# Score operands built on the chip, one weight matrix quantised by GpSimd, and no barrier at the second norm

**Profile.** One profiled execution on the slowest core, in us unless ns is written; L12 is line 12 of the kernel. 1 busy time (PEld: TensorE's weight loads), 2 busy tenths in 40 slices (PEclk: granted clock), 3 DMA queues, 4 the chain that ended last, 5 costly groups with the idle time before them and its releaser, 6 DMA issues. The chain is left out here.

```text
span 721.1 us, 11535 instructions; the slowest of 8 cores (712.1 to 721.1 us)
## 1 busy us (share of the span) xinstructions
PE 570.5 (79%) x4397; PEld 355.6 (49%) x4397; DVE 506.6 (70%) x744; ACT 339.0 (47%) x446; POOL 295.8 (41%) x223
## 2 busy tenths in 40 slices
PE   0599889999999999945899888770690627869996
PEld 0477436777777777712455444440470314434443
DVE  5599873799987878712599788863897656867413
ACT  1543335889777767600345444452501311145772
POOL 0344272633465641016158999963348311100000
PEclk9879989999999999978899999965596677989998
DMA  8495064999999999349035554532961571010000
GB/s 238 154 280 193 2 187 119 302 298 329 315 321 317 328 322 335 125 102 265 3 113 179 160 159 154 161 127 55 318 240 39 77 82 27 1 62 2 3 2 31
DMA packets 47598, 117.66 MB, mean 163 GB/s; under 512 B 8219, under 2 KB 11931, under 8 KB 43152
## 3 DMA queue, kind: packets, MB, share of 16 engines
q1 hardware_dynamic: 38576, 91.21, 41.6%
q0 software_dynamic: 8960, 25.63, 11.7%
HBM read 99.56 MB, written 20.48 MB: 166 GB/s over the span
## 5 line engine op out<-in xcount | busy, mean ns | idle before, releaser
L661 POOL DMA_INDIRECT ex_xg<-rows_scratch,m_tokens x64 | 97.5, 1524 | 100.6 <-PE bank L812 78.5
L751 DVE SCALAR_TENSOR_TENSOR ex_wl<-m_ex_stage,ex_wh 128x2048 f16<-128x2048 f32 x32 | 73.5, 2296 | 20.6 <-ACT ex_wh L682 12.1
L62 PE MATMUL bank<-ex_xT,ex_wh 128*128 128x256 f16 x256 | 69.8, 273 | 0.0
L63 PE MATMUL bank<-ex_xT,ex_wl 128*128 128x256 f16 x256 | 69.8, 273 | 0.0
L61 PE MATMUL bank<-ex_xT,ex_wh 128*128 128x256 f16 x256 | 69.8, 273 | 0.0
L996 POOL DMA_INDIRECT la_parts<-y_scratch,m_slots x48 | 60.0, 1249 | 14.0 <-issue 13.3
L682 ACT ACTIVATE ex_wh<-m_ex_stage 128x2048 f16<-128x2048 f32 x32 | 60.9, 1902 | 4.1 <-PEq L230 4.1
L1658 DVE TENSOR_REDUCE m_mx<-bank 128x1 f32<-128x512 f32 (+2 forms) x96 | 48.1, 551 | 16.7 <-PE bank L1760 13.4
L61 PE MATMUL bank<-m_la_parts,m_xhl 128*128 128x512 f16 x96 | 38.4, 400 | 17.3 <-POOL la_v L1025 10.0
L1635 ACT ACTIVATE m_stage<-bank 128x1024 f32<-128x1024 f32 (+3 forms) x64 | 40.9, 649 | 22.1 <-PE bank L1779 14.8
L61 PE MATMUL bank<-ex_wh,ex_hh 128*128 128x512 f16 x128 | 48.5, 379 | 0.0
(11 more groups left out here) (285 smaller groups left out, 1543.5 us busy)
## 6 DMA issues: line engine op xcount, KB each, us to landing
m_ex_stage<-in_WE SPq DMA_DIRECT2D x34, 1024.0 KB
y_scratch<-ex_y SPq DMA_DIRECT2D x32, 512.0 KB
m_x<-in_x SPq DMA_DIRECT2D x16, 256.0 KB, 3.9
la_side<-in_w1T SPq DMA_DIRECT2D x8, 512.0 KB, 6.2
la_side<-in_w2T SPq DMA_DIRECT2D x8, 512.0 KB, 6.3
m_stage<-in_w1T SPq DMA_DIRECT2D x4, 1024.0 KB, 13.7
m_stage<-in_w2T SPq DMA_DIRECT2D x4, 1024.0 KB, 15.0
rows_scratch<-ln_xt SPq DMA_DIRECT2D x8, 256.0 KB, 2.2
```

Source lines behind the costliest of these rows:

```text
L62: pe.matmul(out, w_hi, x_lo, start=False, stop=False, **kw)
L63: return pe.matmul(out, w_lo, x_hi, start=False, stop=stop, **kw)
L661: pool.indirect_dma_start(xg[:, t % XR, :], None, m.rows_dram, bass.IndirectOffsetOnAxis(ap=m.tokens[:, at:at + 1], axis=0), **bound).then ...
L751: dve.scalar_tensor_tensor(wl[:, i % WR, :], stage[:, i % SR, :], WS, wh[:, i % WR, :], ALU.mult, ALU.subtract).then_inc(w_lo, 1)
```

**Old kernel.**

| what | value |
|---|---|
| time, median of 3 (lowest to highest) | 727.41 us (726.23 to 727.45) |
| profiled execution | 722.92 us, span of the slowest core 721.1 us |
| spans of the 8 cores | 712.1 to 721.1 us, mean granted clock 0.896 to 0.914 |
| linear attention ends, second norm begins | 493.8 us, 499.5 us |
| second norm to end of `project_qkv` | 499.5 to 560.7 us |
| `attention_and_ffn` begins; its feed-forward sum is taken | 563.3 us; 640.4 us |
| PE busy in 580 to 600 us | 3.96 of 20 us |
| DVE, a piece quantised (two operations) | 1.60 + 2.76 us on average |
| the 96 reductions of the maxima | 48.1 us, 0.55 us each |
| one step of the feed-forward network alone (573 to 583 us) | 1.9 us |

**Computes.**

```python
x = L0_attn_x                                   # (2, 1024, 512)
xn = _layernorm(x)
s = _L0_attn_ref(xn, ...)                       # linear attention, state summed over chunks of 64
g = _silu(_L0_ffn_ref(xn, ...))                 # 32 experts, 6 per token, and a shared one
x = x + s * g
xn = _layernorm(x)
# second layer, attention: 32 heads of 16, 8 key/value heads, rope, causal
q, k, v = heads(xn @ wq.T), heads(xn @ wk.T), heads(xn @ wv.T)
q, k = _apply_rope(q, cos, sin), _apply_rope(k, cos, sin)
attn = softmax(q @ k^T / sqrt(16) + mask)
s = (attn @ v) @ wo.T
# second layer, feed-forward with ternary weights
scale = mean(abs(w)); w_q = sign(w) * (abs(w) >= 0.7 * scale)     # w1 (2048, 512) and w2 (512, 2048)
g = _silu(gelu(xn @ w1_q.T + b1) @ w2_q.T + b2)
x = x + s * g
```

**Change tried.** In the linear attention the last experts' sum (`combine`) moves ahead of the second state of the last block, and the low parts and the sums into x of the last steps go from GpSimd to VectorE. The clearing of semaphores and the barrier ahead of the second norm are gone. In `project_qkv` the rotated parts stay on the chip: matmuls with 0/1 matrices (`picks`) put them on their partitions in PSUM, and ScalarE and VectorE copy them to `qs` and `ks`; the keys' halves are projected a second time with the halves swapped. The values are projected in steps 2 and 5 of the feed-forward network. GpSimd quantises w2 in pieces of 128x512, eight in `project_qkv` and eight in the steps `DOWN_AT`; VectorE quantises w1. The stage for the ternary weights is a ring of four pieces, so the last four are loaded in `attention_and_ffn`. The 48 early maxima lie in steps 1 to 12. The core of the diff:

```diff
 def load_ternary(sp, m, n):
     k, w = divmod(n, 2)
-    sp.dma_start(m.stage[w][:, k], m.ternary[w * PIECES + k]).then_inc(m.staged[n], 16)
+    if n >= STAGE_RING:
+        if w:
+            sp.wait_ge(m.down_quantised, DC * (k - STAGE_RING // 2 + 1))
+        else:
+            sp.wait_ge(m.up_quantised, k - STAGE_RING // 2 + 1)
+    sp.dma_start(m.stage[:, n % STAGE_RING], m.ternary[w * PIECES + k]).then_inc(m.staged[n], 16)
...
+                for table, name in ((m.cos1, "cos1"), (m.sin1, "sin1"), (m.cosq, "cosq"), (m.sinq, "sinq"),
+                                    (m.k_units, "k_units")):
+                    sp.dma_start(table[:, :], m.d[name]).then_inc(m.angles_loaded, 16)
+                load_ternary(sp, m, 0)
+                sp.dma_start(m.picks[:, :, :], m.d["picks"]).then_inc(m.picks_loaded, 16)
+                for n in range(1, STAGE_RING):
                     load_ternary(sp, m, n)
...
+            nc.clear_and_free_semaphores(m.past)
...
-            low(NB - 1)
             silu_of(NB - 1)
-            add_x(NB - 2)
-            add_x(NB - 1)
...
+            def low(j):
+                dve.wait_ge(ao_hi, j + 1)
+                dve.tensor_tensor(aol[:, j % 2], ag[:, :, :], aoh[:, j % 2], ALU.subtract).then_inc(ao_lo, 1)
+            def add_x(j):
+                dve.wait_ge(o_biased, j + 1)
+                dve.wait_ge(silu_done, j + 1)
+                dve.tensor_tensor(s[:, j % 2, :], s[:, j % 2, :], silu[:, j % 2, :], ALU.mult).then_inc(o_gated, 1)
+                dve.wait_ge(o_gated, j + 1)
+                dve.wait_ge(m.x_loaded[j], 32)
+                dve.wait_ge(x_added, j)
+                dve.tensor_tensor(m.x[:, j, :], m.x[:, j, :], s[:, j % 2, :], ALU.add).then_inc(x_added, 1)
...
+                if j + 1 == NB:
+                    combine(j)
...
+                    low(j)
+                else:
+                    combine(j)
                 if j >= 3:
                     moments_of(j - 3)
+            add_x(NB - 2)
+            moments_of(NB - 3)
             dve.wait_ge(side_used, SIDES)
             dve.tensor_reduce(m.magnitude[:, :], sums[:, :, :], AX.X, ALU.add)
             bias_o(NB - 1)
-            moments_of(NB - 3)
+            add_x(NB - 1)
...
+def quantise_down(pool, m, n):
+    k, c = divmod(n, DC)
+    to = m.w2[:, n, :]
+    weight = m.stage[:, (2 * k + 1) % STAGE_RING, c]
+    above = m.above[:, n % 2, :]
+    pool.wait_ge(m.staged[2 * k + 1], 16)
+    pool.tensor_scalar(to, weight, m.thr[:, 1, 1:2], None, ALU.is_le)
+    pool.tensor_scalar(above, weight, m.thr[:, 0, 1:2], None, ALU.is_ge).then_inc(m.below[1], 1)
+    pool.wait_ge(m.below[1], n + 1)
+    ins = pool.tensor_tensor(to, above, to, ALU.subtract)
+    ins.then_inc(m.down_quantised, 1)
...
+    for g in range(HALF_G):
+        at = g % 2 * ROWS + STACK
+        sp.dma_start(m.qs[at:at + 2, h * HALF_G + g].rearrange("p r h q -> p r (h q)"),
+                     m.m_dram[h].rearrange("a (r g) n -> g a r n", g=HALF_G)[g]).then_inc(m.max_loaded[h], 16)
...
-            for n in range(STAGED_FIRST, 2 * PIECES):
-                load_ternary(sp, m, n)
-            for n, (kind, i) in enumerate(units):
-                rows, cols = size(n)
-                sp.wait_ge(lo_done, n + 1)
-                dst = m.k_dram[:, :, :, i * TT:(i + 1) * TT] if kind == "k" else m.q_dram[:, :, i * P:(i + 1) * P]
-                sp.dma_start(dst.rearrange("a b p n -> p a b n"), pr[0:rows, n % 2, :, :, 0:cols]).then_inc(stored[n % 2], 16)
-            for s in stored:
-                sp.wait_ge(s, UN // 2 * 16)
...
+                act.activation(half[:, n, 0, :], rot[:, n % 2, :], ACT.Copy).then_inc(hi_done, 1)
+            for n in range(KP):
+                act.wait_ge(picked, n + 1)
+                act.activation(k_kept_at(n), m.bank[:, n % RING, :], ACT.Identity, bias=m.k_units[:, 0:1]).then_inc(k_kept, 1)
+            act.wait_ge(zeroed, 2)
+            for n in range(2 * QB):
+                act.wait_ge(picked, KP + n + 1)
+                act.activation(q_kept_at(n, 0), q_picked(n, 0), ACT.Copy).then_inc(q_kept[0], 1)
...
+                if n < K_UNITS:
+                    tok = slice(n * TT, (n + 1) * TT)
+                    dve.tensor_tensor(x1[:, b, :], m.bank[:, 2 * n, :], m.cos1[:, tok], ALU.mult)
+                    dve.tensor_tensor(x2[:, b, :], m.bank[:, 2 * n + 1, :], m.sin1[:, tok], ALU.mult).then_inc(mults, 1)
+                    dve.wait_ge(mults, n + 1)
+                    dve.tensor_tensor(rot[:, b, :], x1[:, b, :], x2[:, b, :], ALU.add).then_inc(turned, 1)
+                else:
+                    at = m.bank[:, 2 + n, :].rearrange("p (a t) -> p a t", a=2)
+                    two = lambda x: x[:, b, :].rearrange("p (a t) -> p a t", a=2)
+                    every = lambda x: x[:, :].unsqueeze(1).broadcast_to([P, 2, QN])
+                    dve.tensor_tensor(two(x1), at, every(m.cosq), ALU.mult)
+                    dve.tensor_tensor(two(x2), at, every(m.sinq), ALU.mult).then_inc(mults, 1)
+                    dve.wait_ge(mults, n + 1)
+                    dve.wait_ge(lo_done, n - 1)
+                    dve.tensor_tensor(two(rot)[:, 0], two(x1)[:, 0], two(x2)[:, 1], ALU.subtract)
+                    dve.tensor_tensor(two(rot)[:, 1], two(x1)[:, 1], two(x2)[:, 0], ALU.add).then_inc(turned, 1)
+            def low(n):
+                dve.wait_ge(hi_done, n + 1)
+                dve.tensor_tensor(half[:, n, 1, :], rot[:, n % 2, :], half[:, n, 0, :], ALU.subtract).then_inc(lo_done, 1)
...
                 turn(n)
-            for n in range(UN + 1, EARLY):
-                quantise(dve, m, n)
+                low(n)
+            dve.wait_ge(zeroed, 2)
+            for n in range(2 * QB):
+                dve.wait_ge(picked, KP + n + 1)
+                dve.tensor_copy(q_kept_at(n, 1), q_picked(n, 1)).then_inc(q_kept[1], 1)
         @block.gpsimd
         def _(pool):
-            for n in range(UN):
-                rows, cols = size(n)
-                b = n % 2
-                pool.wait_ge(mults, n + 1)
-                if n >= 2:
-                    pool.wait_ge(lo_done, n - 1)
-                x = lambda i: t1[0:rows, b, i, 0:cols]
-                pool.tensor_tensor(ev[0:rows, b, 0, 0:cols], x(0), x(1), ALU.subtract)
-                pool.tensor_tensor(ev[0:rows, b, 1, 0:cols], x(2), x(3), ALU.add).then_inc(turned, 1)
-                pool.wait_ge(turned, n + 1)
-                pool.wait_ge(hi_done, n + 1)
-                if n >= 2:
-                    pool.wait_ge(stored[b], n // 2 * 16)
-                pool.tensor_tensor(pr[0:rows, b, 1, :, 0:cols], ev[0:rows, b, :, 0:cols], pr[0:rows, b, 0, :, 0:cols],
-                                   ALU.subtract).then_inc(lo_done, 1)
+            q = m.qs[:, :, :, :, :].rearrange("p (g b) r h q -> p b g (r h q)", b=2)
+            for b in range(2):
+                pool.memset(q[(1 - b) * ROWS:(2 - b) * ROWS, b], 0.0).then_inc(zeroed, 1)
+            pool.wait_ge(zeroed, 2)
+            for n in range(2 * DC):
+                quantise_down(pool, m, n)
...
+            def pick_k(n):
+                u, pair = divmod(n, PAIRS)
+                pe.wait_ge(lo_done, u + 1)
+                free_after(pe, n)
+                for a in range(2):
+                    mm = pe.matmul(m.bank[:, n % RING, :], m.picks[:, 2 * pair + a, :], half[:, u, a, :],
+                                   start=(a == 0), stop=(a == 1))
+                mm.then_inc(picked, 1)
...
-    ALONE, JOINED_AT, HANDED_AT = 6, 8, 13
+    JOINED_AT, HANDED_AT = 1, 13
+    QUANTISED_AT = (0, 3, 7)
+    DOWN_AT = (0, 1, 3, 4, 6, 7, 9, 10)
+    VALUES_AT = (2, 5)
...
-            flat = lambda x: x.rearrange("p h n -> p (h n)")
             sp.dma_start(b1[:, :], m.d["b1T"]).then_inc(loaded, 16)
-            sp.dma_start(flat(ks[STACK:ROWS]), m.d["units"].partition_broadcast(HD)).then_inc(m.rows_set, 16)
-            sp.dma_start(flat(qs[STACK:ROWS]), m.d["zeros"].partition_broadcast(HD)).then_inc(m.rows_set, 16)
-            for slot, (qp, kp) in enumerate(SLOTS):
-                for i in range(2):
-                    at = slot * HD + i * HH
-                    sp.dma_start(ks[at:at + HH], m.k_dram[kp, i].rearrange("(h i) n -> i h n", i=HH)).then_inc(q_loaded, 16)
-                    sp.dma_start(qs[at:at + HH], m.q_dram[qp, i].rearrange("(h i) n -> i h n", i=HH)).then_inc(q_loaded, 16)
-            sp.dma_start(far[:, :, :], m.d["far"]).then_inc(q_loaded, 16)
+            sp.dma_start(far[:, :, :], m.d["far"]).then_inc(far_loaded, 16)
             sp.dma_start(b2[:, :], m.d["b2"].partition_broadcast(P)).then_inc(b2_loaded, 16)
+            load_ternary(sp, m, STAGE_RING)
             for r in range(NB):
                 for i in range(2):
                     at = (r % 4) * QT + i * OWN
                     sp.dma_start(m.x_own[at:at + OWN, r // 4, :], m.x[i * CHUNK:i * CHUNK + OWN, r, :]
                                  ).then_inc(m.own_loaded, 16)
```

(169 more changed lines are left out.)

139 lines of the change are left out of this document (52 added, 87 removed).

**Forecast.** It took no engine to be full, with hand-overs between the stages setting the end. Savings of 7 us (seam), 15 (projection) and 10 (feed-forward) sum to 32 us, giving 695 us, 8 times in 10 between 685 and 705 us.

**Effect.** Slower: a run takes 1.2% more time than it did.

The changed kernel takes 736.61 us (732.80 to 737.11, four runs) where the kernel before takes 727.43 us: the ratio is 1.0119, with a 95% interval of 1.0084 to 1.0154. It is slower by 9 us. The profiled execution took 736.61 us, its slowest core 734.8 us.

The account below looks back on a forecast made before the run.

Parts of the forecast that it names:

- The barrier: Between linear attention and second norm: without the barrier, 1 us is left of the 5.68 us gap.
- The end of the linear attention: Last sums on VectorE and the experts' sum moved ahead take about 2 us off the end of the linear attention.
- the danger: End of the linear attention: the experts' sum moved ahead may delay the last state; no size given.
- The projection: `project_qkv`: GpSimd ends near 547 us, saving 15 us, taking in the values moved out.
- the price of GpSimd's quantising and clearing: Projection: 8 pieces of 3 operations at about 1.16 us, 28 us, after 3 to 4 us of clearing.
- the rest of the chain: Projection: VectorE quantises one piece only, and the turns and picks should end near 545 us.
- The feed-forward stage: Feed-forward stage, 77 us before: falls to 68 us, 9 to 10 us less.
- The wait for the stacked rows: Feed-forward stage: about 16 us of waiting for the stacked rows goes, with the copies.
- this head: Feed-forward start: a w2 piece loaded after 16 small loads lets steps 1 and on start about 15 us in.
- The pace of the steps: Feed-forward steps 1 to 12: about 3.5 us each, bound by reductions, quantising and the values' matmuls; 42 us.
- The rival: Projection and feed-forward: GpSimd's quantising costs 8 us a piece, not 3.5, sets both stages; about 750 us; chance of slower 0.04.

**Why the prediction was wrong.**

It forecast 695 us, in a range of 685 to 705, and was sure by 95% of a faster kernel; 736.6 us and slower came out. **The main cause is that GpSimd was given the quantising of w2, and above all a piece of it to finish in step 0 of the feed-forward network, for which it waited 14.3 us while TensorE stood idle for 15.3.** With w2 quantised by VectorE instead, in larger pieces and with none in steps 0 and 1, the changed kernel took 711.3 us, 1.8% under the kernel before (ratio 0.9816) where the changed one is 1.2% over it: 3.0%, or 22 us. By the lengths of the stages 18.9 us of the gain lie in the feed-forward stage, nearly all ahead of its step 2, and 5.5 us in the projection. How much of it GpSimd would keep with its pieces in later steps wasn't tried. A second, smaller cause is the experts' sum ahead of the last state, 5 us. With w2 on VectorE and the sum back behind the gate the kernel took 702.3 us in the one execution that can be compared. That this lies in the forecast range is in part luck: there the low half of step 1 came 5 us into the feed-forward stage, where the forecast had put 15, while steps 1 to 12 took 51 us where it had put 42.

Point by point:

- **The barrier (5 us forecast, of 5.7 us between the blocks).** Right. From the last sum into x to the first instruction of the norm went 5.7 us before and 0.3 us after.
- **The end of the linear attention (2 us less forecast).** Wrong, 5 us more. The text named the danger, that the sum might delay the last state, and put no number on it. The sum can't start before its gathered rows are there: VectorE waited 5.07 us for them and then added for 5.79 us, and the last state began 12 us behind the first one instead of 2.9. With the sum put back behind the gate, the last block of the linear attention fell from 27.4 to 22.5 us. That is the length it had before the change too (22.4 us), so moving the last low part and sums from GpSimd to VectorE, for which 2 us was counted, brought nothing.
- **The projection (15 us less forecast).** Wrong, 0.8 us less, from 46.1 to 45.3. The step that failed is the price of GpSimd's quantising and clearing, 28 us and 3 to 4 us. Three operations of 1.16 us were counted for a piece, after a subtraction seen on that engine. The comparison with a threshold costs 1.57 us undisturbed, so a piece costs 1.57 + 1.57 + 1.15 = 4.3 us, and up to 7.0 us while VectorE quantises beside it. The eight pieces took 37.5 us and the clearing 7.1 us, 13 us more than counted. GpSimd ended at 564.2 us, 7.8 us after the last picked part had been copied. The second step that failed is the rest of the chain, the turns, picks and copies: the forecast had them end at 545 us, 28 us after the first low part of the weights, and on the profiled core they took 37.4 us from there (519.0 to 556.4). With VectorE quantising they took 34 to 37 us and the stage 39.8, as VectorE still quantised a piece for 3.8 us behind the last copy. So even there only 6.3 of the 15 us came. What in the chain was counted too short wasn't tried alone.
- **The feed-forward stage (10 us less forecast).** Wrong, 12.5 us more, 89.7 instead of 77.2 us. The wait for the stacked rows did go, as forecast. In its place came a wait that the prediction had seen: it let step 1 start 15 us into the block, as the first piece to be quantised there stands behind 16 small loads. On the profiled core GpSimd started on that piece only 19.3 us into the block, and needed 4.3 us for it. The low half of step 1 stood in line behind this piece and came at 23.5 us. The forecast was 15 us for this head, 42 for steps 1 to 12 and 11 for the last three; by the low halves of steps 1 and 13 the profiled core took 23.5, 53 and 14 us. Moving the load ahead of the small ones cut the wait only from 14.3 to 8.35 us, and the stage by 5.4 us, since that load, issued right behind another of 1 MB, landed only after 11.5 us. Without a piece in step 0, the low half of step 2 came 8.0 us into the block instead of 28.5, and the stage took 70.8 us.
- **The pace of the steps (3.5 us forecast).** Too low. From the low half of step 2 to that of step 13 the changed kernel took 48 us, 4.4 us for a step, and the kernel with VectorE's quantising just as much. TensorE was busy for 37 and 39 of these 48 us, which alone is 3.4 to 3.5 us a step; the forecast was made of reductions, quantising and matmuls and has no term for its waits on other engines. In the changed kernel it waited 7.2 us for GpSimd's low halves and 3.8 us for VectorE's reductions, and with w2 on VectorE 9.3 us for the reductions. Neither wait was removed alone.
- **The rival.** The text's way to a slower kernel was GpSimd's quantising at 8 us a piece, setting the length of both stages, with 750 us. It named the right engine and came out half: the pieces cost 4.3 to 7.0 us and GpSimd did end the projection last, at 564.2 us where the rival had 584. The 86 us or more that it gave the feed-forward stage were met (89.7) by another way, the wait for one piece, so that agreement is luck. Its chance of 0.04 was far too low, since the price of the new operation rested on a row of another operation.

The Trainium skill, page "GPSIMD Engine Reference", section "Engine selection", puts elementwise work on VectorE, and GpSimd at about twice its time for two inputs; of one input it says "1-input is roughly line-rate". For two inputs, a GpSimd subtraction of 128x512 from float32 to float16 took 1.16 us in the kernel before and VectorE's 0.69 us in the changed one, 1.7 times, near that rule. For one input the trace doesn't agree: the comparison of 128x512 took 1.57 us on GpSimd, and VectorE's of 128x2048 took 1.28 us when undisturbed, 0.32 us for as much data, so the ratio is 4.9. Here the measurement decides.

The same page, section "Specifications", says that GpSimd shares its interfaces to the on-chip memory with VectorE and contends there with some of VectorE's instructions, those with two inputs from that memory among them. The trace agrees: the comparison took 1.57 us with VectorE idle (583.8 us), and 3.38 us when it began 0.4 us behind VectorE's second quantising operation (600.3 us), which has two such inputs. It doesn't do so in every overlap: at 526.4 us GpSimd's comparison began 0.14 us ahead of such an operation and took 1.57 us, and VectorE's took 2.68 us instead of 2.35. No run here tests whether the order of the two decides.

**What to carry to other kernels.**

- Price an operation that moves to another engine from that engine's own row of the same operation. Where there is none, take the forecast twice, with the price doubled, before giving a chance.
- In an engine that works in order, a helper's job placed ahead of a step's own work passes every wait of its own on to that step. Place it where its data has surely landed, as the sum behind the gate and the pieces in steps 5 and 9 were.
- When a store and its reload go, look at what then ends last in the stage. Here it was the engine that had been given the freed time.
- A pace made up from busy times leaves out the hand-overs: TensorE was busy for 3.4 us of a step that took 4.4.

**What was not expected of the hardware.**

- A comparison of 128x512 float32 with a threshold to float16 costs GpSimd 1.57 us, more than a subtraction of two float16 tiles of that size, 1.15 us. A piece of 128x2048 costs it 4 x 4.3 = 17.2 us; VectorE does it in 1.28 + 2.35 = 3.6 us.
- Clearing 64x4096 float16 took GpSimd 3.5 us, twice.
- Engines lengthen each other both ways: beside GpSimd's clearing VectorE's comparison of 128x2048 took 3.46 us instead of 1.28, and beside VectorE's quantising GpSimd's of 128x512 took 3.38 us instead of 1.57.
- A load of 1 MB issued right behind another one, with small ones behind, landed after 11.5 us; the sixteen small loads of x (32 KB each) kept SyncE issuing for 10.8 to 11.2 us.
- TensorE's granted clock was 0.50, the lower of its two levels (1.2 of 2.4 GHz), when the feed-forward block began after 8 us without matmuls, and low again after the 14 us of the wait: 0.60 over the first 7 us, with 128x512 matmuls at 0.63 us. From 594 to 598 us it was 1.00, with such matmuls at 0.38 us.
